# Attention inside a fused transformer block: the low share of the probabilities for two chunks in one GpSimd instruction

## The edit

GpSimd now forms the low half for two neighbouring chunks in one instruction and does it for all 48 chunks of an item; `prob` and `p_lo` are laid out in pairs, a second chunk directly behind the first, and VectorE's `lo_part` is gone. The product with the values runs 10 chunks behind instead of 8. The reciprocal of the row sums is written to PSUM beside the sums, ahead of the addition of the parts, and the division reads it there; the buffer of a head is freed after the division instead of after the reciprocal. The shift's high part is written by a maximum over one element and not a copy, its negative is written beside the maxima, and the low part is a sum over the two instead of a subtraction.

```diff
-    LAG, RP, SB, FB = 8, 16, 2, 4
-    LO_ON_DVE = tuple(FG0 + 2 * GT * h + GT - 1 for h in (0, 2))
+    LAG, RP, SB, FB = 10, 16, 2, 4
+    def width(n):
+        return G - P * second[n % NC][3]
+
+    def place_in_pair(n):
+        start = width(n - 1) if n % 2 else 0
+        return n // 2 % (RP // 2), slice(start, start + width(n))
...
-        prob = s.sb("prob", [P, RP, G])
-        p_lo = s.sb("p_lo", [P, RP, G], F16)
+        prob = s.sb("prob", [P, RP // 2, 2 * G])
+        p_lo = s.sb("p_lo", [P, RP // 2, 2 * G], F16)
...
-            for n in range(NC * ITEMS):
-                if n % NC in LO_ON_DVE:
-                    continue
-                r, w = n % RP, G - P * second[n % NC][3]
-                pool.wait_ge(exp_ready, n + 1)
-                nc.gpsimd.tensor_tensor(p_lo[:, r, :w], prob[:, r, :w], high_half(r)[:, :w], ALU.subtract).then_inc(lo_by_pool, 1)
+            for n in range(0, NC * ITEMS, 2):
+                r, w = n // 2 % (RP // 2), width(n) + width(n + 1)
+                pool.wait_ge(exp_ready, n + 2)
+                nc.gpsimd.tensor_tensor(p_lo[:, r, :w], prob[:, r, :w], high_half(r)[:, :w], ALU.subtract).then_inc(lo_ready, 1)
...
-                    if n >= RP:
-                        act.wait_ge(pv_done, n + 1 - RP)
-                    nc.scalar.activation(prob[:, n % RP, :w], ps_second[:, n % SB, :w], ACT.Exp, scale=SCALE).then_inc(exp_ready, 1)
+                    if n >= RP and n % 2 == 0:
+                        act.wait_ge(pv_done, n + 2 - RP)
+                    nc.scalar.activation(prob[:, r, cols], ps_second[:, n % SB, :width(n)], ACT.Exp, scale=SCALE).then_inc(exp_ready, 1)
...
-                src = negmax[:, :, tiles].rearrange("p h t -> p t h")
-                nc.vector.tensor_copy(shiftc[:, tiles, 0:2 * HI:2], src).then_inc(shift_hi_made, 1)
+                pair = negmax[:, :, tiles].rearrange("p h t k -> p t h k")
+                hi, lo = shiftc[:, tiles, 0:2 * HI:2], shiftc[:, tiles, 1:2 * HI:2]
+                nc.vector.tensor_reduce(hi, pair[:, :, :, 0:1], AX_X, ALU.max).then_inc(shift_hi_made, 1)
                 dve.wait_ge(shift_hi_made, NG * i + g + 1)
-                nc.vector.tensor_tensor(shiftc[:, tiles, 1:2 * HI:2], src, shiftc[:, tiles, 0:2 * HI:2].bitcast(F32),
-                                        ALU.subtract).then_inc(shift_written, 1)
-
-            def lo_part(n):
-                r = n % RP
-                dve.wait_ge(exp_ready, n + 1)
-                nc.vector.tensor_tensor(p_lo[:, r], prob[:, r], high_half(r), ALU.subtract).then_inc(lo_by_dve, 1)
+                nc.vector.tensor_reduce(pair[:, :, :, 1], hi.bitcast(F32).unsqueeze(3), AX_X, ALU.max, negate=True).then_inc(hi_negated, 1)
+                dve.wait_ge(hi_negated, NG * i + g + 1)
+                with nc.allow_low_precision(reason="the remainder is an operand of fp32r matmuls"):
+                    nc.vector.tensor_reduce(lo, pair, AX_X, ALU.add).then_inc(shift_written, 1)
...
-                nc.vector.reciprocal(recip[:, m % 2], acc[:, :, 0]).then_inc(recip_ready, 1)
+                dve.wait_ge(pv_done, last_chunk(m) + 1)
+                nc.vector.reciprocal(ps_ctx[:, m % 2, GT * VW:GT * VW + GT], acc[:, :, 0]).then_inc(recip_ready, 1)
...
-                                        recip[:, m % 2].unsqueeze(2).broadcast_to([P, GT, D]), ALU.mult).then_inc(ctx_ready, 1)
+                                        ps_ctx[:, m % 2, GT * VW:GT * VW + GT].unsqueeze(2).broadcast_to([P, GT, D]), ALU.mult).then_inc(ctx_ready, 1)
...
-                for back, step in enumerate((add_parts, invert, divide)):
-                    if n - back in finish_at:
-                        step(finish_at[n - back])
-                if 2 <= n < NC * ITEMS and (n - 2) % NC in LO_ON_DVE:
-                    lo_part(n - 2)
+                if n in finish_at:
+                    invert(finish_at[n])
+                    add_parts(finish_at[n])
+                if n - 1 in finish_at:
+                    divide(finish_at[n - 1])
...
                 if kt == 0 and m >= 2:
-                    pe.wait_ge(recip_ready, m - 1)
-                pe.wait_ge(lo_by_dve if c in LO_ON_DVE else lo_by_pool, lo_count(n))
+                    pe.wait_ge(ctx_ready, m - 1)
+                pe.wait_ge(lo_ready, n // 2 + 1)
```

More of the change, by code:

```diff
@@ L526, in attention_phase @@
         pmax = s.sb("pmax", [P, HI, GT, 2])
-        negmax = s.sb("negmax", [P, HI, TT])
+        negmax = s.sb("negmax", [P, HI, TT, 2])
         shiftc = s.sb("shiftc", [P, TT, P], F32R)
         stage = s.sb("stage", [2 * HI, NG, G], F32R)
-        prob = s.sb("prob", [P, RP, G])
-        p_lo = s.sb("p_lo", [P, RP, G], F16)
+        prob = s.sb("prob", [P, RP // 2, 2 * G])
+        p_lo = s.sb("p_lo", [P, RP // 2, 2 * G], F16)
         parts = s.sb("parts", [P, 2, GT, D])
-        recip = s.sb("recip", [P, 2, GT])
         ctx_sb = s.sb("ctx_sb", [P, 2, TT, W])
@@ L543, in attention_phase @@
         first_done, first_read = s.sem("first_done"), s.sem("first_read")
-        negmax_made, shift_hi_made, shift_written = s.sem("negmax_made"), s.sem("shift_hi_made"), s.sem("shift_written")
+        negmax_made, shift_hi_made, hi_negated, shift_written = s.sem("negmax_made"), s.sem("shift_hi_made"), s.sem("hi_negated"), s.sem("shift_written")
         shift_in_psum, stage_ready = s.sem("shift_in_psum"), s.sem("stage_ready")
@@ L547, in attention_phase @@
         second_done, exp_ready = s.sem("second_done"), s.sem("exp_ready")
-        lo_by_dve, lo_by_pool = s.sem("lo_by_dve"), s.sem("lo_by_pool")
+        lo_ready = s.sem("lo_ready")
         pv_done = s.sem("pv_done")
@@ L666, in _ @@
                     n = NC * i + c
-                    w = G - P * second[c][3]
+                    r, cols = place_in_pair(n)
                     act.wait_ge(second_done, n + 1)
-                    if n >= RP:
-                        act.wait_ge(pv_done, n + 1 - RP)
-                    nc.scalar.activation(prob[:, n % RP, :w], ps_second[:, n % SB, :w], ACT.Exp, scale=SCALE).then_inc(exp_ready, 1)
+                    if n >= RP and n % 2 == 0:
+                        act.wait_ge(pv_done, n + 2 - RP)
+                    nc.scalar.activation(prob[:, r, cols], ps_second[:, n % SB, :width(n)], ACT.Exp, scale=SCALE).then_inc(exp_ready, 1)
                     if c == SHIFT1_AT and i >= 1:
@@ L689, in reduce @@
                 dve.wait_ge(first_done, f + 1)
-                out = negmax[:, h, t:t + 1] if g == 0 else pmax[:, h, t - GT, part:part + 1]
+                out = negmax[:, h, t, 0:1] if g == 0 else pmax[:, h, t - GT, part:part + 1]
                 nc.vector.tensor_reduce(out, ps_first[:, slot(FIRST, f), :w], AX_X, ALU.max, negate=True).then_inc(first_read, 1)
@@ L698, in write_shift @@
                     dve.wait_ge(first_read, NC * i + NC)
-                    nc.vector.tensor_reduce(negmax[:, :, tiles], pmax[:], AX_X, ALU.min).then_inc(negmax_made, 1)
+                    nc.vector.tensor_reduce(negmax[:, :, tiles, 0], pmax[:], AX_X, ALU.min).then_inc(negmax_made, 1)
                     dve.wait_ge(negmax_made, i + 1)
@@ L702, in write_shift @@
                     dve.wait_ge(shift_in_psum, NG * (i - 1) + g + 1)
-                src = negmax[:, :, tiles].rearrange("p h t -> p t h")
-                nc.vector.tensor_copy(shiftc[:, tiles, 0:2 * HI:2], src).then_inc(shift_hi_made, 1)
+                pair = negmax[:, :, tiles].rearrange("p h t k -> p t h k")
+                hi, lo = shiftc[:, tiles, 0:2 * HI:2], shiftc[:, tiles, 1:2 * HI:2]
+                nc.vector.tensor_reduce(hi, pair[:, :, :, 0:1], AX_X, ALU.max).then_inc(shift_hi_made, 1)
                 dve.wait_ge(shift_hi_made, NG * i + g + 1)
-                nc.vector.tensor_tensor(shiftc[:, tiles, 1:2 * HI:2], src, shiftc[:, tiles, 0:2 * HI:2].bitcast(F32),
-                                        ALU.subtract).then_inc(shift_written, 1)
-            def lo_part(n):
-                r = n % RP
-                dve.wait_ge(exp_ready, n + 1)
-                nc.vector.tensor_tensor(p_lo[:, r], prob[:, r], high_half(r), ALU.subtract).then_inc(lo_by_dve, 1)
+                nc.vector.tensor_reduce(pair[:, :, :, 1], hi.bitcast(F32).unsqueeze(3), AX_X, ALU.max, negate=True).then_inc(hi_negated, 1)
+                dve.wait_ge(hi_negated, NG * i + g + 1)
+                with nc.allow_low_precision(reason="the remainder is an operand of fp32r matmuls"):
+                    nc.vector.tensor_reduce(lo, pair, AX_X, ALU.add).then_inc(shift_written, 1)
             def add_parts(m):
                 acc = ps_ctx[:, m % 2, 0:GT * VW].rearrange("p (t w) -> p t w", w=VW)
-                dve.wait_ge(pv_done, last_chunk(m) + 1)
                 nc.vector.tensor_reduce(parts[:, m % 2], acc[:, :, 1:VW].rearrange("p t (a d) -> p t d a", d=D), AX_X,
@@ L793, in with_v @@
                 g, h, kt, t0 = second[c]
-                u, m, r = i % 2, 8 * i + HI * g + h, n % RP
```

(7 more changed lines are left out.)

## The computation

```python
scores = einsum('bhqd,bhkd->bhqk', q, k) * SCALE
scores = where(tok_mask, scores, -inf)      # causal in blocks of 64 tokens
attn = softmax(scores, axis=-1)
ctx = einsum('bhqk,bhkd->bhqd', attn, v)
```

## The kernel as it stood

| what | value |
|---|---|
| median of three runs | 2204.95 us |
| the profiled execution, its own time | 2201.51 us |
| its span | 2199.7 us |
| busy over the span: TensorE / VectorE / ScalarE / GpSimd | 93% / 72% / 52% / 44% |
| stretch 500 to 600 us (attention): TensorE / VectorE / ScalarE / GpSimd busy | 95.23 / 96.14 / 66.19 / 100.00 us of 100 |
| stretch 1200 to 1300 us (experts): the same | 98.94 / 62.34 / 47.43 / 2.55 us of 100 |
| granted TensorE clock, 500 to 600 us | 1.00 of full |

### Profiler output for the unedited kernel

One profiled execution on the slowest core, in us unless ns is written; L12 is line 12 of the kernel. 1 busy time (PEld: TensorE's weight loads), 2 busy tenths in 40 slices (PEclk: granted clock), 3 DMA queues, 4 the chain that ended last, 5 costly groups with the idle time before them and its releaser, 6 DMA issues. The chain is left out here.

```text
span 2199.7 us, 41399 instructions
## 1 busy us (share of the span) xinstructions
PE 2052.7 (93%) x14952; PEld 1714.9 (78%) x14952; DVE 1590.2 (72%) x3465; ACT 1140.7 (52%) x2301; POOL 978.7 (44%) x1451
## 2 busy tenths in 40 slices
PE   6999976999999999979996999999999999999997
PEld 5777754776767676658885988898899998898896
DVE  6676746999999999837884666666666666666665
ACT  4434331666666666646665444444444544444443
POOL 3555432999999999978771000000000000000001
PEclk9999995999999999989997999999999999999998
DMA  6555457544454444238876011111111111111101
GB/s 210 183 179 186 149 184 171 132 118 131 118 129 120 124 126 120 79 91 296 310 281 215 2 58 55 57 58 58 49 58 58 38 35 58 54 58 58 52 22 34
DMA packets 145404, 248.26 MB, mean 113 GB/s; under 512 B 18224, under 2 KB 70512, under 8 KB 145072
## 3 DMA queue, kind: packets, MB, share of 16 engines
q1 hardware_dynamic: 135984, 220.45, 34.3%
q10 hardware_dynamic: 9216, 25.17, 2.9%
HBM read 146.31 MB, written 96.63 MB: 110 GB/s over the span
## 5 line engine op out<-in xcount | busy, mean ns | idle before, releaser
L646 POOL TENSOR_TENSOR b_p_lo<-b_prob 128x512 f16<-128x512 f32 (+3 forms) x736 | 594.2, 845 | 52.5 <-ACT b_prob L671 52.5
L671 ACT ACTIVATE b_prob<-b_ps_second 128x512 f32<-128x512 f32 (+3 forms) x768 | 376.6, 491 | 180.9 <-PE b_ps_second L788 154.1
L1522 ACT ACTIVATE k_raw<-e_ps_h,k_b_sb 128x256 f32<-128x256 f32 x512 | 241.0, 471 | 418.7 <-PE e_ps_h L1651 418.6
L1639 PEld LDWEIGHTS e_ps_h<-k_w,f_w 128*128 128x128 f32 x3072 | 398.2, 188 | 28.1 <-issue 4.8
L1639 PE MATMUL e_ps_h<-k_w,f_w 128*128 128x256 f32 x3072 | 404.3, 280 | 4.9 <-PEq L34 4.4
L1672 PE MATMUL e_ps_y<-f_w,e_h_hi 128*128 128x512 f32 x1024 | 363.4, 395 | 0.0
L788 PE MATMUL b_ps_second<-b_qT,b_kT 128*128 128x512 f32 (+3 forms) x768 | 326.4, 425 | 6.6 <-DMA b_qT<-b_stage 6.4
L1572 DVE TENSOR_TENSOR k_raw<-k_raw,k_x_in 128x256 f32<-128x256 f32 x256 | 107.7, 421 | 303.2 <-ACT k_raw L1522 303.2
L95 POOL TENSOR_TENSOR e_coef<-e_mean_var,k_norm_consts 128x1 f32<-128x1 f32 x32 | 8.8, 274 | 704.3 <-DVE e_mean_var L1609 704.3
L1531 ACT ACTIVATE e_h_hi<-k_raw 128x256 fp32r<-128x256 f32 (+1 forms) x512 | 266.6, 521 | 84.4 <-DVE k_raw L1574 84.4
L802 PEld LDWEIGHTS b_ps_ctx<-b_v,b_prob 128*128 128x128 bf16 x2304 | 183.1, 98 | 157.5 <-POOL b_p_lo L646 64.4
(11 more groups left out here) (155 smaller groups left out, 3566.9 us busy)
## 6 DMA issues: line engine op xcount, KB each, us to landing
qk_cols<-a_qk_sb SPq DMA_DIRECT2D x128, 256.0 KB
b_qT<-qk_cols SPq DMA_DIRECT2D x192, 128.0 KB, 3.2
b_kT<-qk_cols SPq DMA_DIRECT2D x192, 128.0 KB, 3.5
xnT_tiles<-c_xnT ACTq DMA_DIRECT2D x32, 512.0 KB, 4.6
k_w<-xnT_tiles SPq DMA_DIRECT2D x16, 1024.0 KB, 5.2
v_rows<-a_v_sb SPq DMA_DIRECT2D x32, 388.0 KB, 6.1
b_v<-v_rows SPq DMA_DIRECT2D x16, 776.0 KB, 4.7
a_x_sb<-x SPq DMA_DIRECT2D x16, 512.0 KB, 5.6
```

Of the source, the lines that this page charges most:

```text
L646: nc.gpsimd.tensor_tensor(p_lo[:, r, :w], prob[:, r, :w], high_half(r)[:, :w], ALU.subtract).then_inc(lo_by_pool, 1)
L671: nc.scalar.activation(prob[:, n % RP, :w], ps_second[:, n % SB, :w], ACT.Exp, scale=SCALE).then_inc(exp_ready, 1)
L1522: nc.scalar.activation(h[:, f % 2, k], ps_h[:, bank(t, f), 0:G], ACT.Gelu_apprx_tanh, bias=b1_sb[:, f:f + 1]).then_inc((h0_ready, h1_ready ...
L1639: nc.tensor.matmul(ps_h[:, b, 0:G], wts.w1[:, w_, c, cols], xT[:, u, :, x_, c], start=first, stop=False, skip_group_check=True)
```

## Forecast, written ahead of the run

GpSimd was taken to bound the attention: pairs 1.0 us an item, operands perhaps another 1, TensorE allowing about 2; 1.5 expected, times 16 items 24 us less. Predicted 2181 us, 8 times in 10 between 2162 and 2197.

## Timing with the edit

Run time went down by 0.91%.

The kernel after the change takes 2184.61 us (median of four runs, 2182.39 to 2186.42), beside 2205.38 us before (four runs): a ratio of 0.9909, 95% interval 0.9893 to 0.9924, or 20.8 us less. The span of the profiled execution went from 2199.7 to 2183.4 us, and nearly all of that comes from the attention's second passes: GpSimd's low halves ran from 372.48 to 966.66 us before, and from 374.05 to 947.85 us after, 20.4 us less.

The account below looks back on a forecast made before the run.

Parts of the forecast that it names:

- GpSimd sets the pace: In the attention, GpSimd's low halves follow one another without idle time and TensorE waits for them; 37.0 us an item.
- The pairs, 1.0 us an item net: GpSimd's low halves: 22 fewer instructions save 2.8 us an item, 1024 more columns add 1.8 us; 16 us in all.
- VectorE's operands, another 1 us an item: VectorE's short attention operations get a PSUM operand; if 3% of GpSimd's column time was waiting, an item gains another 1 us.
- The 3% of GpSimd's time per column: Assumed share of GpSimd's time per column spent waiting for VectorE's SBUF operations; worth another 1 us an item.
- operations on SBUF seem to wait for GpSimd, and then GpSimd should wait for them too: VectorE's low halves (1153 ns) and divisions (517 ns) take far over their width, so the waiting should go both ways.
- The wait for the shift shrinks or stays: The attention's wait for the shift, 8.5 us in the profiled stretch, would shrink or stay as it was.
- TensorE is the next limit ... no more than about 2 us an item: TensorE's waits for GpSimd, 43.4 us in the stretch, partly its own pipeline, allow a gain of about 2 us an item.
- pairs release work in bursts, TensorE stands before each pair: Strongest way to a slower kernel: with 1024 added columns an item costs 0.6 us more, about 2215 us; slower, chance 0.09.

## Afterwards

### Why the prediction was right in time and direction, and where a step failed

The main cause of the 20.8 us: GpSimd, which sets the pace of the attention, has less to do for an item (one sixteenth of the attention; GpSimd forms the low halves of the probabilities of its 48 chunks): 34.3 us and not 37.0 us, because it issues 24 instructions and not 46 and because VectorE's operations on SBUF are gone or no longer get in its way. With the pairs alone taken out of the change the kernel took 2217.28 us; with the pairs kept, but the reciprocal back in SBUF and the shift again by a copy and a subtraction, it took 2223.47 us. Both are more than the 2204 us that the kernel before took on the same chip, so here neither part gained anything without the other. Both runs kept the lag of 10 chunks and the wait that comes with it; what the pairs alone bring without that wait was not measured.

- **"GpSimd sets the pace": right.** It had no idle time before; and with the spread of the shift issued ahead of the load of the values it again had none for some fifteen items, and the kernel took 2163.64 us.
- **The pairs, 1.0 us an item net: right in mechanism, the fixed part a little small.** The prediction took 129 ns for each instruction saved. Single chunks against pairs, with all else equal, gave 142 ns (37.7 against 34.28 us for 24 instructions). What the two chunks from VectorE cost GpSimd is, by 18432 columns in 34.28 - 24 x 0.142 us, 1024 x 1.675 ns = 1.7 us; the prediction had 1.8. Net that is 1.4 us an item and not 1.0.
- **VectorE's operands, another 1 us an item: near in size, and only half of the story.** The 3% of GpSimd's time per column that this was worked out from had no row behind it, so the size is luck. From 37.7 us for 48 single chunks with VectorE's new operands, less two chunks (2 x 0.142 + 1.7 us), 35.7 us would have been the kernel before without contention; it took 37.0, so about 1.3 us an item was contention on GpSimd's side. This 1.3 us is a remainder: with the pairs, the reciprocal in SBUF and the old form of the shift cost GpSimd 0.6 us an item (34.83 against 34.24 us), the reciprocal in SBUF alone 0.4 us, and no run separates what the two low halves on VectorE cost it. But the prediction said "operations on SBUF seem to wait for GpSimd, and then GpSimd should wait for them too", and with pairs most of the waiting is VectorE's: with these operands put back, a division took up to 1692 ns against 278, and TensorE stood before the shift. The Trainium skill, in "SBUF — State Buffer", sections "SBUF: two separate sides" and "Who interferes with whom", has the rule for this: a VectorE instruction with two inputs in SBUF contends with a GpSimd instruction that reads SBUF, and whichever starts first keeps the shared ports for its whole instruction. The divisions agree: 278 ns with one operand in PSUM, single chunks or pairs beside them, and without it a wait of up to about 1.4 us (1692 - 278 ns), less than one pair of 1895 ns. The low halves that stayed on VectorE, with single chunks of 1038 ns beside them, do not all fit a wait for one instruction: one of the two in an item took 0.81 us, the other 5.1 to 7.4 us, in the case shown until GpSimd had nothing left to do. There the measurement differs from the rule, and it decides; the cause stays open.
- **"The wait for the shift shrinks or stays": the wait for VectorE's part of it went, the wait for its transfer grew.** TensorE no longer waits for VectorE to write the shift (8.5 us in 438 us before), but waits 14.7 us (4.0 before) for the transfer that spreads it.
- **"TensorE is the next limit ... no more than about 2 us an item": this step failed.** The item's 1.5 us (37.0 to about 35.5) came out as forecast, but TensorE did not set it, and that the time agrees is luck: the parts gained 2.7 us an item and not 2.0, and about 1.2 us of that went to a wait that the prediction did not have. The limit itself was no more than a guess: the 43.4 us of waits for GpSimd that it was taken from are 3.7 us an item, and no row gave the part that was taken off as TensorE's own pipeline. What took the 1.2 us was a queue: SyncE issued the spread of the shift (the transfers that put the row maxima into the operands of the second pass) behind a load of values that waits for the product with the values, and a lag of 10 chunks, which the prediction passed over, makes that wait longer. With the spread issued first the kernel took 2163.64 us, with a lag of 8 and nothing else 2167.96 us. With the spread first, TensorE did the same work in 34.28 us an item, 2.8 us less than before.
- **The slower side, "pairs release work in bursts, TensorE stands before each pair": did not come.** TensorE's weight loads waited 10.7 us for GpSimd in the stretch, against 43.4 us before.

The sum: 37.0 us, + 2.0 for two more chunks on GpSimd, - 1.3 contention, - 3.4 for 24 instructions, + 1.2 idle gives 35.5 us an item (the contention being the remainder above); 1.5 us less in some fourteen full items makes 21 us, and 20.8 us were measured.

### What to carry to other kernels

When VectorE and GpSimd both stream through SBUF, give VectorE's short operations an operand in PSUM, or write a short copy or subtraction as a reduction, and take the long SBUF operations away from VectorE at the same time: here each half of that alone was a loss (2261 us with the long ones left, 2223 us with the short ones left beside pairs). When the engine that sets the pace gets faster, look at what its neighbours' queues issue in order; a transfer standing behind an unrelated wait, or two more chunks of lag, can give back as much as was won. For the cost of one instruction on an engine whose instructions overlap, count how many fit into a stretch, and do not go by the mean of its rows.

### What the runs showed of the hardware

- A VectorE copy of 16 elements a partition, SBUF to SBUF, took 0.16 to 0.91 us beside GpSimd pairs; a reduction of as many, with its operands in SBUF too, took 0.18 us.
- Of an item's two low halves on VectorE beside single chunks on GpSimd, one took 0.81 us and the other waited through several GpSimd instructions in a row, 5.63 us in the one shown, while GpSimd ran its chunks at an even pace.
- GpSimd's subtraction (fp32 and the bf16 half of it in, f16 out) ran at 1.675 ns a column and 142 ns an instruction, and in the kernel after the change a run of an item's 24 instructions without a gap took 34.24 or 34.25 us. With the divisions back in SBUF it took 34.63 or 34.64 us.
- TensorE came back from a stop of 4.14 us at the lower of its two levels, 0.50 of full speed, as the windows of the run with VectorE's operands changed and single chunks kept show.
